# An adaptive-norm block in slots: another order of queries and output projection in each slot, the spike count's end in PSUM, and the engine loop written out

## The chip, the core and the metric

The kernel runs on one core of a Trainium2 chip. The metric is the device time of one execution in microseconds (us); lower is better. The engines are TensorE (PE in the profile; its weight loads are PEld), VectorE (DVE), ScalarE (ACT), GpSimd (POOL) and SyncE (SP), which only issues DMAs here.

## The reference

8 x 1024 tokens of 256 channels, float32. `c` gives six rows for each batch: shift, scale and gain of the attention stage (sa, ca, ga) and of the feed-forward stage (sb, cb, gb); the gains are held away from zero.

```
h = layernorm(x) * (1 + ca) + sa
q, v = h @ Wq.T, h @ Wv.T;  gate = silu(h @ Wg.T)
state[t] = lam[head] * state[t-1] + v[t]                  # within a batch
y = (layernorm(q * state) * gamma + beta) * gate
x1 = x + ga * (y @ Wo.T)
m = layernorm(x1) * (1 + cb) + sb
drive = relu(m @ Wfc.T)^2 @ Wproj.T                        # 256 -> 1024 -> 256
spikes = how often, in 5 steps, mem = 0.9 mem + drive - reset passes 1
out = x1 + gb * spikes / 5
```

## The kernel before, in words

The 8192 tokens are 16 tiles of T = 512 (NT = 16, two tiles a batch); a tile lies as [128 channels, 2 halves, 512 tokens]. The work is a pipeline of slots written by hand: slot s does stage S of tile s+4 (x's statistics), X of s+3 (x normalised and modulated to h), A of s+2 (values, scan, queries, gates, y), B of s+1 (output projection, x1, m), 0 of s (hidden layer and its projection), E of s-1 (spikes and result). Every engine has its own `slot(s, p)`, the order of its instructions; semaphores tie them. `slots` calls it for s = 0, 1 as written out code, for s = 2 to 11 in an engine loop of two slots an iteration, and for 12 to 16 written out again. A few tiles at the start and at the end are normalised token by token instead (`goes_back`, `turn_back`).

Each matrix product is three passes in float32r on a high and a low part (weights high and low times data high, weights high times data low), so one half of 128 output channels of a 256-channel input takes 6 matmuls of 512 columns (`product`). A slot of TensorE: hidden 0 to 7 (6 matmuls each, 48), project 0 to 7 (48), values, queries, gates and output projection (12 each), and the transposes of x1 and of y, 8 each, which give VectorE the tokens in rows for its statistics. The low parts are subtractions on VectorE (h_low, z_low, m_low) and on GpSimd (`low`, for the 8 hidden chunks); the high parts are copies on ScalarE (h_high, z_high, m_high, hidden_high).

PSUM has four tiles of [128, 1024]: fc_ps holds two hidden chunks in turn, drive the sum of all project chunks, and pair0 and pair1 take turns in the order values (0), output projection (1), queries (0), x1's transposes (1), gates (0), y's transposes (1). TensorE's order is hidden 0, 1, values, hidden 2, 3, attn_out, hidden 4, queries, x1_to_tokens, project 0, gates, y_to_tokens, hidden 5, project 1, hidden 6, project 2, hidden 7, project 3 to 7. project 0 waits for drive_read, queries for the scans (L1056), attn_out for z_hi and z_lo.

VectorE's order (L791): spike pass 0, gated, spike pass 1, 2, z_low, spike pass 3, 4, scan of both halves, last_residual, attn_residual, q_times_state, statistics of m, then x's centring and scaling, y's statistics, x's statistics, h_low, m normalised, y normalised, m_low. A spike pass (L689) compares drive with a threshold and adds to the count in spikes. The row statistics go through GpSimd (inverse_std), SP and DRAM (statistics_out, statistics_in) and come back over all partitions as rows_x, rows_m, rows_y. last_residual writes to result, which has two buffers as x1 has.

ScalarE (L504): for each hidden chunk relu, square, high; z_high between chunks 0 and 1; gating and modulate_x behind chunk 4, h_high behind chunk 5, modulate_m, m_high and affine_y behind chunk 7. GpSimd (L377): low 0 to 4, inverse_std m and y, low 5, inverse_std x, low 6, 7.

## Time and profile before

| | before |
|---|---|
| time, median of 3 runs | 612.72 us (611.8 to 612.97) |
| the profiled execution, its time | 612.71 us |
| its span in the profile | 610.9 us |
| mean granted clock of TensorE | 0.996 |
| TensorE busy | 590.7 us, 97%, 2664 matmuls |
| VectorE busy | 504.8 us, 83% |
| ScalarE busy | 370.5 us, 61% |
| GpSimd busy | 263.9 us, 43% |
| chain that ended last | TensorE 84%, VectorE 6%, DMA 3% |

The page gives busy times, the chain of work that ended last and the costliest groups. Shares are means over 17 slots and the stages before the first; the order of the work inside one slot is seen in the timeline, and what an engine stood still for in the table of waits. A matmul's row in the timeline overlaps the next one's; the starts tell the pace.

### The profile page before, as it was taken

How to read it: one execution, taken by the hardware profiler on the slowest of the kernel's cores; microseconds unless marked ns; L12 is line 12 of the kernel's file. 1: busy time of each engine (PE TensorE's matmuls, PEld its weight loads, DVE VectorE, ACT ScalarE, POOL GpSimd, SP SyncE). 2: the span in 40 equal slices, each digit the busy share in tenths (PEclk: the TensorE clock that was granted, in tenths of full speed). 3: DMA queues.
4: the chain of work that ended last, by engine and by line, in shares of the span. 5: the costliest groups of instructions: out<-in, count | busy, mean ns of one | idle time of the engine just before them, and what ended most of it. 6: DMA issues, size and time to landing. Idle time of an engine off the chain costs nothing.

```text
span 610.9 us, 8167 instructions
## 1 busy us (share of the span) xinstructions
PE 590.7 (97%) x2664; PEld 479.8 (79%) x2664; DVE 504.8 (83%) x872; ACT 370.5 (61%) x546; POOL 263.9 (43%) x235
## 2 busy tenths in 40 slices
PE   4979999999999999999999999999999999999995
PEld 4856878888888888888888888888888887888873
DVE  4888789798988979888797989889798886948397
ACT  3433775765747576574757657475765747657570
POOL 1453644534444453443445344444534443443460
PEclk9999999999999999999999999999999999999998
DMA  9322151332516124250522325052242403010000
GB/s 348 135 104 104 35 174 69 74 135 71 173 35 163 78 71 135 69 172 35 155 86 69 137 69 172 35 143 98 71 136 69 139 35 104 35 36 22 13 35 34
DMA packets 27828, 59.16 MB, mean 97 GB/s; under 512 B 13216, under 2 KB 13216, under 8 KB 27552
## 3 DMA queue, kind: packets, MB, share of 16 engines
q1 hardware_dynamic: 27520, 58.11, 29.7%
q10 hardware_dynamic: 288, 0.79, 0.3%
q8 instruction: 11, 0.18, 0.1%
q14 instruction: 9, 0.07, 0.1%
HBM read 50.34 MB, written 8.56 MB: 96 GB/s over the span
## 4 chain that ended last, share of the span: by engine, by line
PE 84%; DVE 6%; DMA 3%; POOL 1%; issue 1%; ACT 0%; SPq 0%
PE fc_ps L939 28%; PE drive L981 26%; PE pair L939 25%; PE pair L946 4%; DMA rows_y<-stat_rows_y 2%; DMA stat_rows_y<-moments_y 1%; DVE by_token L685 1%; DVE state L704 1%; DMA stat_rows_m<-moments_m 1%; DVE stats_y L639 0%; DVE spikes L784 0%; DVE stats_m L639 0%; DVE y L660 0%; DVE y L667 0%; DVE m_lo L741 0%
## 5 line engine op out<-in xcount | busy, mean ns | idle before, releaser
L374 POOL TENSOR_TENSOR sq_lo<-hidden_f,sq_hi 128x512 fp32r<-128x512 f32 x126 | 174.1, 1388 | 191.8 <-ACT sq_hi L445 189.7
L435 ACT ACTIVATE hidden_f<-fc_ps 128x512 f32<-128x512 f32 x128 | 76.1, 595 | 77.1 <-PE fc_ps L939 76.9
L981 PE MATMUL drive<-sq_hi,proj_hi 128*128 128x512 f32 x256 | 103.1, 403 | 0.1
L939 PE MATMUL fc_ps<-m_hi,fc_hi 128*128 128x512 f32 x256 | 102.8, 402 | 0.0
L981 PE MATMUL drive<-sq_lo,proj_hi 128*128 128x512 f32 x256 | 101.5, 396 | 0.0
L939 PE MATMUL fc_ps<-m_hi,fc_lo 128*128 128x512 f32 x256 | 101.5, 396 | 0.0
L981 PE MATMUL drive<-sq_hi,proj_lo 128*128 128x512 f32 x256 | 101.4, 396 | 0.0
L445 ACT ACTIVATE sq_hi<-hidden_f 128x512 fp32r<-128x512 f32 x128 | 80.8, 633 | 6.0 <-DVE hidden_f L765 2.2
L441 ACT ACTIVATE hidden_f<-hidden_f 128x512 f32<-128x512 f32 x124 | 78.3, 633 | 6.2
L939 PE MATMUL fc_ps<-m_lo,fc_hi 128*128 128x512 f32 x256 | 81.0, 398 | 0.9 <-DVE m_lo L741 0.9
L696 DVE SCALAR_TENSOR_TENSOR spikes<-drive,spikes 128x1024 f32<-128x1024 f32 x60 | 73.2, 1220 | 1.1
L939 PE MATMUL pair<-h_hi,qvg_hi 128*128 128x512 f32 x176 | 71.0, 403 | 0.5 <-DVE state L704 0.4
L939 PE MATMUL pair<-h_hi,qvg_lo 128*128 128x512 f32 x176 | 70.3, 399 | 0.0
L455 ACT ACTIVATE gate<-pair 128x1024 f32<-128x1024 f32 x14 | 14.4, 1025 | 82.0 <-PE pair L939 82.0
L939 PEld LDWEIGHTS fc_ps<-m_lo,fc_hi 128*128 128x128 f32 x256 | 48.0, 188 | 13.7 <-DVE m_lo L741 2.2
L981 PEld LDWEIGHTS drive<-sq_hi,proj_hi 128*128 128x128 f32 x256 | 48.4, 189 | 11.7 <-DVE sq_lo L769 0.8
L939 PEld LDWEIGHTS fc_ps<-m_hi,fc_hi 128*128 128x128 f32 x256 | 48.4, 189 | 11.5 <-ACT hidden_f L435 0.4
L981 PEld LDWEIGHTS drive<-sq_lo,proj_hi 128*128 128x128 f32 x256 | 48.2, 188 | 11.7
L939 PEld LDWEIGHTS fc_ps<-m_hi,fc_lo 128*128 128x128 f32 x256 | 48.3, 189 | 11.0
L981 PEld LDWEIGHTS drive<-sq_hi,proj_lo 128*128 128x128 f32 x256 | 48.3, 189 | 10.9
L939 PE MATMUL pair<-h_lo,qvg_hi 128*128 128x512 f32 x176 | 56.1, 400 | 0.0
L939 PEld LDWEIGHTS pair<-h_hi,qvg_hi 128*128 128x128 f32 x176 | 33.6, 191 | 9.2 <-DVE state L704 1.2
(117 smaller groups left out, 981.4 us busy)
## 6 DMA issues: line engine op xcount, KB each, us to landing
xt<-x_tok SPq DMA_DIRECT2D x16, 512.0 KB, 5.7
xc<-x_ch SPq DMA_DIRECT2D x16, 512.0 KB, 7.0
out_ch<-result SPq DMA_DIRECT2D x15, 512.0 KB, 2.7
h<-x_ch SPq DMA_DIRECT2D x14, 512.0 KB, 6.3
rows_x<-stat_rows_x SPq DMA_DIRECT2D x14, 512.0 KB, 4.8
rows_m<-stat_rows_m SPq DMA_DIRECT2D x14, 512.0 KB, 4.0
rows_y<-stat_rows_y SPq DMA_DIRECT2D x13, 512.0 KB, 4.2
hidden_f<-w_mod SPq DMA_DIRECT2D x3, 512.0 KB, 6.4
```

The lines of the kernel that those rows point to most:

```text
L374: nc.gpsimd.tensor_tensor(sq_lo[:, k, :], sq[:, k % SQ, :], sq_hi[:, k, :].bitcast(F32), ALU.subtract).then_inc(sq_lo_ready, 1)
L435: nc.scalar.activation(relu[:, k % RELU, :], half(fc_ps, k % 2), ACT.Relu).then_inc(relu_ready, 1)
L441: nc.scalar.activation(sq[:, k % SQ, :], relu[:, k % RELU, :], ACT.Square).then_inc(sq_ready, 1)
L445: nc.scalar.activation(sq_hi[:, k, :], sq[:, k % SQ, :], ACT.Copy).then_inc(sq_hi_ready, 1)
L455: nc.scalar.activation(gate[:, :, :].rearrange("p h t -> p (h t)"), g_sums(s)[:, :], ACT.Silu).then_inc(gate_ready, 1)
L685: last = nc.vector.tensor_scalar(by_token[:, order % 2, c, :], source, moments[k][:, 0, c:c + 1], moments[k][:, 1, c:c + 1], ALU.subtract, ...
L696: last = nc.vector.scalar_tensor_tensor(count, drive[:, :], THETA[k], count, ALU.is_gt, ALU.add)
L704: nc.vector.tensor_tensor_scan(state[:, a, k, :], lam[:, k:k + 1].to_broadcast([P, T]), half(VV, k), state[:, 1 - a, k, T - 1:T] if a else ...
L939: last = nc.tensor.matmul(out, w[:, columns:columns + P], x, start=i == 0, stop=i == n - 1)
L946: last = nc.tensor.transpose(out[:, c * D + k * P:c * D + (k + 1) * P], source[:, k, :].rearrange("q (p c) -> q c p", c=C)[:, c, :], ident ...
L981: last = nc.tensor.matmul(half(drive, j), w[:, k, j * P:(j + 1) * P], x[:, k, :], start=k == 0 and i == 0, stop=k == F - 1 and i == 2)
```

## The change

- The queries come right behind the values, and the output projection right behind the queries; hidden 2 and 3 follow, then x1's transposes, hidden 4, gates, project 0, y's transposes, and the rest as before.
- The PSUM tiles: values pair0, queries pair1, output projection pair0, x1's transposes pair0, gates pair1, y's transposes pair0. So attn_out waits for both scans. For tile 2, whose queries are computed ahead of slot 0 in pair0, it waits for y_ready.
- VectorE: spike pass 0, 1, gated, 2, scan of half 0, z_low, scan of half 1, q_times_state, spike pass 3, attn_residual, spike pass 4, last_residual; x's statistics ahead of y's, x's and y's moments, h_low; m normalised, m_low, y normalised.
- Spike pass 4 writes the count to drive (PSUM); last_residual reads it there and writes in place of x1, which has four buffers; result is gone, and project 0 waits for result_ready in place of drive_read.
- ScalarE: square 0 ahead of z_high, high 0 behind it; h_high ahead of chunk 5. GpSimd: inverse_std m ahead of low 4, inverse_std x behind low 7. SP: the store stands between statistics_out and statistics_in of m.
- All 17 slots are written out; there is no engine loop.

```diff
...
-        x1 = sb("x1", [P, 2, H, T])
+        RING = 4
+        x1 = sb("x1", [P, RING, H, T])
...
-        result = sb("result", [P, 2, H, T])
...
-        proj_done, spike_step, drive_read, result_ready = map(
-            sem, ("proj_done", "spike_step", "drive_read", "result_ready"))
+        proj_done, spike_step, result_ready = map(sem, ("proj_done", "spike_step", "result_ready"))
         def wait(engine, semaphore, value):
...
-        LOOP = (1, (NT - S) // 2)
         def slots(engine, slot):
-            for s in range(0, 2 * LOOP[0]):
-                slot(s, s % 2)
-            with engine.Fori(*LOOP) as i:
-                for p in range(2):
-                    slot(i * 2 + p, p)
-            for s in range(2 * LOOP[1], NT - E):
-                slot(s, s % 2)
+            for s in range(0, NT - E):
+                slot(s, s % RING)
...
-            return fc_ps if isinstance(s, int) and s < 0 else QQ
+            return fc_ps if before(s) else pair[0] if starts(s) else pair[1]
+        def g_sums(s):
+            return drive if before(s) else pair[1]
+        def o_sums(s):
+            return pair[1] if before(s) else pair[0]
+        def x1_tokens(s):
+            return pair[1] if before(s) else pair[0]
         def y_tokens(s):
-            return drive if isinstance(s, int) and s == -1 else TA
+            return pair[1] if isinstance(s, int) and s == -2 else drive if before(s) else pair[0]
-        def g_sums(s):
-            return drive if isinstance(s, int) and s < 0 else GG
         def half(ap, k):
...
             def statistics_in(k, t):
+            def store(t, r):
+                q = r % 2
+                if isinstance(t, int) and t == NT - 1:
+                    for k in range(H):
+                        sp.wait_ge(result_ready, t + 1 + k)
+                        sp.dma_start(channels(out_ch, t)[:, k, :], x1[:, r, k, :]).then_inc(stored[q], 16)
+                else:
+                    wait(sp, result_ready, t + 1)
+                    sp.dma_start(channels(out_ch, t), x1[:, r, :, :]).then_inc(stored[q], 16)
             def load_modulation(i):
...
+                if live(s, E):
+                    store(s + E, (p + E) % RING)
+                if live(s, B) and not goes_back("m", s):
...
             def slot(s, p):
-                    for k in range(5):
+                    for k in range(4):
+                if live(s, 0):
+                    low(s, 4)
-                if live(s, S):
-                    inverse_std("x", s + S)
+                if live(s, S):
+                    inverse_std("x", s + S)
...
-                if starts(s):
+                if live(s, 0):
+                    hidden_square(s, 0)
+                if live(s, B) and not last_z:
-                    hidden_relu(s, 1)
-                    for part in (hidden_square, hidden_high):
-                        for k in range(2):
-                            part(s, k)
-                else:
-                    if live(s, 0):
-                        hidden(s, 0)
-                    if live(s, B) and not last_z:
-                        z_high(s)
-                    if live(s, 0):
-                        hidden(s, 1)
+                if live(s, 0):
+                    hidden_high(s, 0)
+                    hidden(s, 1)
...
-                if live(s, 0):
-                    hidden(s, 5)
-                if live(s, X):
-                    hidden(s, 6)
-                    hidden(s, 7)
+                    for k in range(5, F):
+                        hidden(s, k)
...
-                source = x1[:, (p + B) % 2, i, :] if k == "m" else NORM[k][:, i, :]
+                source = x1[:, (p + B) % RING, i, :] if k == "m" else NORM[k][:, i, :]
...
-                    wait(dve, spike_step, (STEPS - 1) * t + k)
-                    last = nc.vector.scalar_tensor_tensor(count, drive[:, :], THETA[k], count,
-                                                          ALU.is_gt, ALU.add)
-                last.then_inc(spike_step if k < STEPS - 1 else drive_read, 1)
+                    wait(dve, spike_step, STEPS * t + k)
+                    last = nc.vector.scalar_tensor_tensor(count if k < STEPS - 1 else drive[:, :], drive[:, :],
+                                                          THETA[k], count, ALU.is_gt, ALU.add)
+                last.then_inc(spike_step, 1)
             def scan(s, p, halves=range(H)):
...
             def last_residual(s, p):
-                t, q = s + E, (p + E) % 2
-                wait(dve, drive_read, t + 1)
-                wait(dve, stored[q], 16 * (t // 2) if isinstance(t, int) else (t - q) * 8)
+                t, r = s + E, (p + E) % RING
+                wait(dve, spike_step, STEPS * (t + 1))
-                    last = nc.vector.scalar_tensor_tensor(result[:, q, k, :], spikes[:, k, :],
-                                                          at(GAIN_B, k, s, p, E), x1[:, q, k, :],
+                    last = nc.vector.scalar_tensor_tensor(x1[:, r, k, :], half(drive, k),
+                                                          at(GAIN_B, k, s, p, E), x1[:, r, k, :],
             def attn_residual(s, p):
-                t, r = s + B, (p + B) % 2
-                wait(dve, xc_in[r], 16 * (t // 2 + 1) if isinstance(t, int) else (t - r) * 8 + 16)
-                wait(dve, result_ready, t - 1)
+                t, r, q = s + B, (p + B) % RING, (p + B) % 2
+                wait(dve, xc_in[q], 16 * (t // 2 + 1) if isinstance(t, int) else (t - q) * 8 + 16)
+                wait(dve, stored[q], 16 * (t // 2 - 1) if isinstance(t, int) else (t - q) * 8 - 16)
-                    last = nc.vector.scalar_tensor_tensor(x1[:, r, k, :], half(WO, k),
-                                                          at(GAIN_A, k, s, p, B), xc[:, r, k, :],
+                    last = nc.vector.scalar_tensor_tensor(x1[:, r, k, :], half(o_sums(s), k),
+                                                          at(GAIN_A, k, s, p, B), xc[:, q, k, :],
             def q_times_state(s, p):
-                if isinstance(s, int) and s < 0:
-                    dve.wait_ge(scanned, H * (t + 1))
+                wait(dve, scanned, H * (t + 1))
...
             def last_spikes(s, p):
...
-                            dve.wait_ge(spike_step, (STEPS - 1) * (t + j) + k)
-                            last = nc.vector.scalar_tensor_tensor(spikes[:, j, :], half(drive, j), theta,
-                                                                  spikes[:, j, :], ALU.is_gt, ALU.add)
-                        last.then_inc(spike_step if k < STEPS - 1 else drive_read, 1)
-                    dve.wait_ge(drive_read, t + j + 1)
-                    nc.vector.scalar_tensor_tensor(result[:, q, j, :], spikes[:, j, :], at(GAIN_B, j, s, p, E),
-                                                   x1[:, q, j, :], ALU.mult, ALU.add).then_inc(result_ready, 1)
+                            dve.wait_ge(spike_step, STEPS * (t + j) + k)
+                            last = nc.vector.scalar_tensor_tensor(
+                                spikes[:, j, :] if k < STEPS - 1 else half(drive, j), half(drive, j), theta,
+                                spikes[:, j, :], ALU.is_gt, ALU.add)
+                        last.then_inc(spike_step, 1)
+                    dve.wait_ge(spike_step, STEPS * (t + j + 1))
+                    nc.vector.scalar_tensor_tensor(x1[:, r, j, :], half(drive, j), at(GAIN_B, j, s, p, E),
+                                                   x1[:, r, j, :], ALU.mult, ALU.add).then_inc(result_ready, 1)
             def slot(s, p):
...
-                elif live(s, B):
+                if live(s, E):
+                    spike_pass(s, 1)
+                if live(s, B) and not last_z:
-                    spike_pass(s, 1)
+                if live(s, A) and not starts(s):
+                    scan(s, p, [0])
+                if live(s, A) and not starts(s):
+                    scan(s, p, [1])
+                if live(s, A):
+                    wait(dve, z_lo_ready, s + B + 1)
+                    q_times_state(s, p)
+                if live(s, B):
+                    attn_residual(s, p)
+                if live(s, E):
-                if live(s, A) and not starts(s):
-                    scan(s, p)
-                if live(s, E):
-                if live(s, B):
-                    attn_residual(s, p)
-                if live(s, A):
-                    q_times_state(s, p)
...
+                if live(s, S):
+                    stats_of("x", s, p)
+                if live(s, S):
+                    stats_settled("x", s)
+                    moments_of("x")
+                if live(s, A):
-                    nc.vector.tensor_copy(settled[:, :], minus_half[:, 0:1])
-                if live(s, S):
-                    stats_of("x", s, p)
-                    stats_settled("x", s)
-                if live(s, S):
-                    moments_of("x")
+                if live(s, B):
+                    m_low(s, p)
-                if live(s, B):
-                    m_low(s, p)
...
             def project(s, k, halves=range(H)):
-                    wait(pe, drive_read, s)
+                    wait(pe, result_ready, s)
...
-                    product(half(WO, k), parts, k * P,
+                    product(half(o_sums(s), k), parts, k * P,
...
             def slot(s, p):
-                    last_slot(s, p)
+                    last_slot(s, p % 2)
-                if live(s, 0):
-                    hidden(s, p, 0)
-                    hidden(s, p, 1)
+                q = p % 2
+                if live(s, 0):
+                    hidden(s, q, 0)
+                    hidden(s, q, 1)
+                    wait(pe, stats_ready["m"], s + B)
-                if live(s, 0):
-                    hidden(s, p, 2)
-                    hidden(s, p, 3)
+                    wait(pe, gate_ready, s + A)
+                    queries(s, p)
+                    if live(s, A):
+                        wait(pe, scanned, H * (s + A + 1))
+                    if starts(s):
+                        pe.wait_ge(y_ready, s + A + 1)
-                    hidden(s, p, 4)
-                if live(s, A) and not starts(s):
-                    wait(pe, scanned, H * (s + A + 1))
-                    queries(s, p)
-                if live(s, B) and live(s, A):
+                    hidden(s, q, 2)
+                    hidden(s, q, 3)
+                if live(s, B):
-                    project(s, 0)
+                    hidden(s, q, 4)
+                if live(s, 0):
+                    project(s, 0)
-                    wait(pe, stats_ready["m"], s + B + 1)
+                    pe.wait_ge(stats_ready["m"], s + B + 1)
-                    hidden(s, p, 5)
-                if live(s, B) and not live(s, A):
-                    x1_to_tokens(s, p)
-                if live(s, 0):
-                    project(s, 1)
-                    hidden(s, p, 6)
-                    project(s, 2)
-                    hidden(s, p, 7)
+                    for k in range(5, F):
+                        hidden(s, q, k)
+                        project(s, k - 4)
-                if live(s, 0):
-                    project(s, 3)
```

## Rows read from the trace of the kernel before

**Rows 1.** Chain that ended last, in time: start us, us, engine, tile, line, count.

```profile
124.36 2.81 PE fc_ps L939 x12
...
160.01 2.81 PE fc_ps L939 x12
...
480.83 2.81 PE fc_ps L939 x12
```

**Rows 2.** Table of waits, TensorE: us in total, times, longest us.

```profile
PE fc_ps L939 <- DVE m_lo L741: 0.9, 2, 0.6
```

**Rows 3.** Timeline, weight loads: start us, us, engine, line, operation, out<-in, count, [idle before].

```profile
203.70 0.19 PEld L939 LDWEIGHTS pair<-z_hi,wo_hi 128*128 128x128 f32 x1
...
230.91 0.19 PEld L939 LDWEIGHTS fc_ps<-m_hi,fc_hi 128*128 128x128 f32 x1
```

**Rows 4.** Timeline, VectorE, slots 3 and 4.

```profile
204.11 2.32 DVE L704 TENSOR_TENSOR_SCAN state<-per_channel,pair 128x512 f32<-128x512 f32 x2
...
223.28 1.25 DVE L660 TENSOR_TENSOR m<-x,rows_m 128x512 f32<-128x512 f32 x2
...
227.42 1.89 DVE L660 TENSOR_TENSOR y<-y,rows_y 128x512 f32<-128x512 f32 x2 [1.68 <-DMA rows_y<-stat_rows_y]
...
229.23 1.28 DVE L667 TENSOR_TENSOR y<-y,rows_y 128x512 f32<-128x512 f32 x2
...
230.43 1.21 DVE L741 TENSOR_TENSOR m_lo<-m,m_hi 128x1024 fp32r<-128x1024 f32 x1
...
231.57 1.21 DVE L693 TENSOR_SCALAR spikes<-drive 128x1024 f32<-128x1024 f32 x1
```

**Rows 5.** Timeline, ScalarE, slot 3.

```profile
199.02 1.05 ACT L498 ACTIVATE z_hi<-y 128x1024 fp32r<-128x1024 f32 x1
...
227.69 1.06 ACT L480 ACTIVATE m_hi<-m 128x1024 fp32r<-128x1024 f32 x1
```

**Rows 6.** Timeline, GpSimd, slot 3.

```profile
199.19 1.30 POOL L374 TENSOR_TENSOR sq_lo<-hidden_f,sq_hi 128x512 fp32r<-128x512 f32 x1 [6.67 <-ACT sq_hi L445]
...
225.38 2.78 POOL L374 TENSOR_TENSOR sq_lo<-hidden_f,sq_hi 128x512 fp32r<-128x512 f32 x2
```

**Rows 7.** Timeline, VectorE and TensorE, at the start of slot 13.

```profile
516.75 1.22 DVE L741 TENSOR_TENSOR m_lo<-m,m_hi 128x1024 fp32r<-128x1024 f32 x1
...
517.02 0.40 PE L939 MATMUL fc_ps<-m_hi,fc_lo 128*128 128x512 f32 x1
...
518.02 0.73 PE L939 MATMUL fc_ps<-m_lo,fc_hi 128*128 128x512 f32 x2 [0.61 <-DVE m_lo L741]
...
518.59 0.40 PE L939 MATMUL fc_ps<-m_hi,fc_hi 128*128 128x512 f32 x1
```

**Rows 8.** Lines of VectorE by shape: count | busy us, mean ns | idle before us.

```profile
L714 DVE SCALAR_TENSOR_TENSOR result<-spikes,mod,x 128x512 f32<-128x512 f32 x30 | 36.0, 1242 | 0.1
...
L725 DVE SCALAR_TENSOR_TENSOR x<-pair,mod,xc 128x512 f32<-128x512 f32 x32 | 22.6, 747 | 6.2 <-PE pair L939 2.7 <-DVE result L714 1.9 <-issue 1.3
```

**Rows 9.** Timeline, slot 0: TensorE's weight loads, VectorE, ScalarE.

```profile
57.61 0.19 PEld L939 LDWEIGHTS fc_ps<-m_hi,fc_lo 128*128 128x128 f32 x1
...
59.19 1.23 DVE L747 TENSOR_TENSOR y<-y,gate 128x1024 f32<-128x1024 f32 x1 [0.55 <-ACT y L485]
...
59.47 0.60 ACT L435 ACTIVATE hidden_f<-fc_ps 128x512 f32<-128x512 f32 x1 [0.32 <-PE fc_ps L939]
```

**Rows 10.** Timeline, slot 15: VectorE, TensorE's weight loads, ScalarE.

```profile
587.34 2.46 DVE L714 SCALAR_TENSOR_TENSOR result<-spikes,mod,x 128x512 f32<-128x512 f32 x2
...
587.63 0.19 PEld L981 LDWEIGHTS drive<-sq_hi,proj_hi 128*128 128x128 f32 x1
...
594.41 0.60 ACT L435 ACTIVATE hidden_f<-fc_ps 128x512 f32<-128x512 f32 x1 [0.53 <-PE fc_ps L939]
```

**Rows 11.** Page, DMA issues: tile<-tensor, count, KB each, us to landing.

```profile
xc<-x_ch SPq DMA_DIRECT2D x16, 512.0 KB, 7.0
...
out_ch<-result SPq DMA_DIRECT2D x15, 512.0 KB, 2.7
```

37 lines of the change are left out of this document (14 added, 23 removed).

## The prediction

> **What bounds the kernel now.** I read the chain of waits first. From slot 1 on it is almost nothing but TensorE: twelve matmuls take 2.81 us, 0.234 us each. Slot 2 begins at 124.36, slot 3 at 160.01, slot 12 at 480.83: 35.65 us for slot 2 and 320.82 us for the nine behind it, 35.65 us each [rows 1]. A slot has 144 big matmuls (33.7 us) and 16 small transposes (the other 1.9 us), so TensorE is dense in every one of them. Then the table of waits: once the slots run, TensorE waited for VectorE's m_lo in two places, 0.9 us of idleness together [rows 2]. So hardly anything can be gained, for the change leaves all matmuls in. It can win these two waits, and it can lose wherever it makes TensorE wait. The question is when each new wait is answered, and this needs VectorE's clock in a slot.
>
> **Slot clock.** L is the moment when TensorE begins the first weight load of a slot. One L is 230.91, the one before it is 35.65 earlier, 195.27. The output projection's first weight load is then at L+8.43 (203.70) [rows 3], behind 36 matmuls (hidden 0 to 3, values). After the change 36 matmuls stand ahead of it again (hidden 0, 1, values, queries), so it is due at L+8.43 again.
>
> **The new wait, the term that decides.** The sums of the output projection now go to pair[0], where the values lie, so attn_out waits for both scans. Before, the scans were waited for by the queries alone, and ended (204.11 + 2.32) long before those came. Now VectorE must have done, ahead of the end of scan 1: spike passes 0, 1, gated, spike pass 2, scan 0, z_low, scan 1.
>
> When does it start? m_low now stands ahead of y's normalisation, and it needs m_hi from ScalarE. m_hi ends at 227.69+1.06 = 228.75, 2.16 us ahead of the next slot's L [rows 5]. It hangs on hidden 7, whose place before the end of the slot isn't changed. VectorE used the time before it for y (centred from 227.42, scaled from 229.23, then m_lo at 230.43, spike pass 0 at 231.57, L+0.66) [rows 4]. After the change: m_low from L-2.1, the next instruction 1.14 later (230.43 to 231.57) at L-0.9, y centred in 1.18 (the pair's 1.25 less the overlap of 0.07), scaled in 1.20 (229.23 to 230.43): spike pass 0 starts at L+1.45, 0.8 us later than now. The idle time that VectorE had ahead of y (it waited for y's rows) now lies ahead of m_low, where nothing of the next slot can use it.
>
> From there with 1.14 a step (an instruction of 1.21 us with the next one overlapping): spike pass 1 waits for pass 0 and starts 1.24 later, L+2.69; gated L+3.83; spike pass 2 L+4.97; scan 0 L+6.11; z_low L+7.23 (a scan is 1.2 us, two in 2.32 [rows 4]); scan 1 L+8.37, end L+9.6.
>
> What does that cost TensorE? In slot 13 m_lo ended at 516.75+1.22 = 517.97 and the matmul went at 518.02, 0.05 later. Its weight load was due at 517.02; three starts later stands 518.59, 1.57 us instead of 0.70: lost 0.87 [rows 7]. So a late release costs (release - due time - 0.13). Here: 9.6 + 0.05 - 8.43 - 0.13 = 1.1 us a slot.
>
> **GpSimd in the way of z_low.** z_low reads two tiles of SBUF. An instruction of that kind, y's centring, took 1.89 us where GpSimd's low 7 ran until 225.38+2.78 = 228.16, and m's centring, of the same size, 1.25 without one: 0.64 more for 0.74 of overlap [rows 4, 6]. Now z_low falls cleanly between low 0 (199.19 to 200.49) and low 1. After the change: gated ends at L+5.05, z_high takes 1.05 [rows 5] to L+6.1, hidden_high 0 then 0.6 to L+6.7, and low 0 runs from there for 1.30 [rows 6], to L+8.05. z_low at L+7.23 meets it for 0.8 us: 0.7 us more, and scan 1 ends at L+10.3. Lost: 1.8 us a slot. Bounds: without any hindrance 1.1; the residual's slowdown (1242 ns on average over 30 with low subtractions beside it, against 747 ns for the like form with one input in PSUM [rows 8]), 1.66 times, gives 0.8 more (1.9). I take the 0.7 of y's centring, which is the nearest: VectorE came second there as here.
>
> The Trainium skill has a rule for this (SBUF — State Buffer, section "Who interferes with whom"): a VectorE instruction with two SBUF inputs and a GpSimd instruction that reads SBUF exclude each other, the one that starts first holds the port for its whole length. By it z_low would begin at L+8.05 and the loss be 1.9 us a slot instead of 1.8; the trace agrees with it within 0.1 us (0.64 against 0.74).
>
> Slots 1 to 13 have both stages: 13 x 1.8 = +23.4 us. It doesn't build up: all of the slot behind attn_out is shifted together, m_hi too.
>
> **The rest.**
> - Slot 0: tile 2's queries lie in pair[0], so here attn_out waits for y_ready, which VectorE's product of queries and state gives, behind z_low. gated ends at 59.19+1.23 = 60.42; ScalarE has relu 0 from 59.47 and now square 0 ahead of z_high, so z_hi is ready at 61.8; z_low from 61.85, one step of 1.12 to the moments of x, 0.3 to q_times_state, at 63.3, end 64.5. Due: second weight load 57.61 + 11 x 0.234 = 60.2. Lost 64.5 + 0.05 - 60.2 - 0.13 = 4.2 [rows 9]. Before, attn_out came two products later and waited for z alone.
> - m_low ahead of y gives back the two waits for m_lo: -0.87 (the start of slot 13, [rows 7]) and -0.6 (that of slot 1: 0.3 of the 0.9 us of idleness [rows 2], and the same 0.3 on top that slot 13 shows): -1.5.
> - Last slot: project 0 now waits for the residual, not for the spike count alone. The count is done at 587.34, the weight load due at 587.63; with the count in PSUM the residual takes 1.41 for its pair (2 x 0.747 less overlap [rows 8]), until 588.75: 1.1 us lost. It lands at the end, for ScalarE's last relu at 594.41 waits for TensorE [rows 10]. +1.1.
> - Residual from PSUM, in place: 2.46 becomes 1.41 us [rows 8, 10], one us of VectorE a slot. It now ends about 6.7 us behind scan 1 and project 0 is due 10.8 us behind it (the output projection, hidden 2 to 4 and the gates, 42 matmuls, and x1's transposes), so it is worth 0. The pass that writes PSUM isn't in the trace: by the rows it costs between 0.2 us less than the pass now (two residual halves with PSUM as a source, 1.41 less an overlap) and 1.66 times as much (0.8 more); under the same cover in the slots, bare once in the last slot and at half size twice in the tail: -0.4 to +1.6 in all. I take 0.
> - settled copy, x's statistics ahead of y's, h_low after both: VectorE waits there for y's transposes and for h_hi anyway: 0.
> - SP: the store goes behind the m statistics and ahead of their way back, 0.35 us of issue and up to 2.7 us of transfer [rows 11] in front of rows_m. x1's transposes come 1.4 us earlier against the slot's end (one hidden product fewer stands ahead of them), and m's normalisation has about 1 us of room: its first half is done at 223.28 + 1.18 + 0.7 = 225.2 [rows 4], and modulate_m starts 1.5 us ahead of m_hi, at 226.2 [rows 5]. Worst case 0.35+2.7-1.4-1.0 = 0.6 us a slot, taken 0. If that cover is gone, m_hi and all of VectorE's chain come later by it.
> - GpSimd: inverse_std x goes behind low 7, so rows_x and the three loads behind it in SP's queue go out some 3 to 4 us later, up to L+3. xc lands 7.0 us after that [rows 11], L+10; attn_residual wants it at L+12.6. 0.
> - Values wait for an older stats_ready and queries for an older gate_ready: both long given. 0.
> - No engine loop: the loop runs slots 2 to 11, and they are exactly as long as the work of TensorE in them [rows 1]: 0, see rival 5.
>
> Sum: 23.4 + 4.2 - 1.5 + 1.1 = +27.2 us. The profiled execution took 612.71 us (span 610.9, 1.8 around it), the median of the three runs is 612.72: 612.7 + 27.2 = 639.9.
>
> **Rivals.**
> 1. *GpSimd doesn't meet z_low* (ScalarE later, or the engines slip past each other): 1.1 us a slot, 14.3 + 3.8 = 630.8. For it: z_low and low 0 are only 0.5 us apart at the start. 15%.
> 2. *VectorE isn't held by m_low* (m_hi comes sooner, or y's rows are what matters): then spike pass 0 could start near L+0.66 as now, and 0.3 to 1.0 us a slot is lost: 620 to 629, say 625. Against it: m_hi stands behind three hidden chunks of ScalarE. 8%.
> 3. *More hindrance*: z_low meets low 1 too (due at about L+8.6), or the m rows come 0.6 us late behind the store: 2.4 us and more a slot, 647.7 to 654. 13%.
> 4. *The other side*: faster. VectorE's seven steps take 8.15 us. If they ended at L+8.5, TensorE would never ask too early; with slot 0's and the last slot's waits hidden too (y_ready by 60.3) the two waits for m_lo (-1.5) would be all that is left: 611.2. It decides from a start of the chain at L+0.35 on, and in the present trace the chain starts at L+0.66. Against it: 1.1 us too much in every slot already before any hindrance. 3%.
> 5. *The loop costs something today*, and the slots written out get shorter. The ten slots of the loop are 35.65 us each, and so much is the sum of their matmuls and transposes [rows 1], so this can give nothing while TensorE waits elsewhere; with rival 4's chain it gives its 611 again. Counted with it, 1%. The Trainium skill (Runtime: NRT & Kernel Launch, section "Instruction fetch mechanics") says that a taken branch breaks the sequential prefetch of code; the trace shows no such stall on TensorE.
>
> **How the numbers follow.** Forecast (1.4 to 2.2 us a slot, 635 to 645): 60%. Rival 1 15%, rival 2 8%, rival 3 13%, rivals 4 and 5 together 4%. Range 626 to 648: it leaves out half of rival 2, the upper part of rival 3, and 4 and 5. A measurement of this kernel tells 0.2%, 1.2 us, from no change. Faster by more 0.03, within it 0.02, slower by more 0.95.
>
> **What would show it.** Right: TensorE waits for state (the scans) at the output projection in slots 1 to 13, 1.5 to 2 us each, and slots 37.4 us apart; one wait of some 4 us for y in slot 0; z_lo at about 1.9 us in place of 1.2; spike pass 0 some 1.4 us behind the first weight load; VectorE idle for ScalarE's m_hi in every slot; no more wait for m_lo. Wrong: slots 35.65 us apart, or TensorE waiting for rows, x1 or the store instead of the scans.

## The result and the profile after

The changed kernel takes 641.10 us (median of four runs, 639.94 to 643.9), the kernel before 612.42 us (median of four; the 612.72 of the forecast was that of three of them): ratio 1.0478, interval 1.0449 to 1.0506. So it is 28.7 us slower; forecast were 27.2 (639.9). The trace is of the longest of the four runs, 643.9 us (span 642.1), 31.2 us more than the profiled execution of before (612.71).

The page of the changed kernel, its span, part 1, the granted clock in part 2, and the shares of the chain in part 4:

```profile
span 642.1 us, 7413 instructions
...
PE 597.6 (93%) x2664; PEld 482.1 (75%) x2664; DVE 510.4 (79%) x858; ACT 372.4 (58%) x546; POOL 266.5 (42%) x235
...
PEclk9999899999999999999999999999999999899999
...
PE 47%; DVE 33%; ACT 9%; DMA 3%; POOL 1%; issue 1%
```

TensorE has the same 2664 matmuls, but a third of the chain that ended last is now VectorE's. Two slices of the clock show an 8: those are two places where TensorE ran at the lower level for some microseconds. Table of waits of the changed kernel (in total, times, longest):

```profile
DVE m_lo L740 <- ACT m_hi L490: 42.7, 16, 8.8
...
DVE m L661 <- DMA rows_m<-stat_rows_m: 34.2, 13, 3.2
...
PE pair L941 <- DVE state L705: 21.5, 14, 2.9
...
PE pair L941 <- DVE y L734: 3.6, 1, 3.6
...
PE drive L983 <- DVE x L714: 0.8, 1, 0.8
```

The waits for m_lo of [rows 2] are gone. TensorE waits for the scans (state) in slots 1 to 13 (the fourteenth wait, 0.4 us, lies ahead of slot 0 and is there before too), and once each for y (slot 0) and for the residual (last slot). VectorE waits for m_hi in every slot. In the chain that ended last, the output projection of slots 0, 1, 2, 12 and 13 (start, duration):

```profile
64.18 5.46 PE pair L941 x12
...
104.19 3.08 PE pair L941 x12
...
141.62 3.08 PE pair L941 x12
...
515.85 3.07 PE pair L941 x12
554.62 4.62 PE pair L941 x12
```

From slot 1 to slot 12 a slot takes (515.85 - 104.19) / 11 = 37.42 us, 1.77 more than the 35.65 of [rows 1]. Slot 13 comes 38.77 behind slot 12, and its twelve matmuls take 4.62 us, those of slot 0 5.46, where the others take 3.08.

Slot 4 closely ([rows 3 to 6] are of slots 4 and 5, if one counts from [rows 1]; their headings say 3 and 4). Its first weight load is at L = 206.05. Timelines of the changed kernel: VectorE, GpSimd, and TensorE's weight loads and matmuls (to be held against [rows 4], [rows 6], [rows 3] and [rows 7]):

```profile
203.97 1.23 DVE L740 TENSOR_TENSOR m_lo<-m,m_hi 128x1024 fp32r<-128x1024 f32 x1 [2.20 <-ACT m_hi L490]
205.12 1.28 DVE L661 TENSOR_TENSOR y<-y,rows_y 128x512 f32<-128x512 f32 x2
206.32 1.28 DVE L668 TENSOR_TENSOR y<-y,rows_y 128x512 f32<-128x512 f32 x2
207.53 1.21 DVE L694 TENSOR_SCALAR spikes<-drive 128x1024 f32<-128x1024 f32 x1
...
213.31 1.89 DVE L750 TENSOR_TENSOR z_lo<-y,z_hi 128x1024 fp32r<-128x1024 f32 x1
215.12 1.21 DVE L705 TENSOR_TENSOR_SCAN state<-per_channel,pair 128x512 f32<-128x512 f32 x1
```

```profile
212.82 1.29 POOL L382 TENSOR_TENSOR sq_lo<-hidden_f,sq_hi 128x512 fp32r<-128x512 f32 x1 [8.65 <-ACT sq_hi L455]
```

```profile
216.38 0.19 PEld L941 LDWEIGHTS pair<-z_hi,wo_hi 128*128 128x128 f32 x1 [1.89 <-DVE state L705]
```

Spike pass 0 starts at L+1.48 (forecast 1.45), z_low at L+7.26 (7.23), low 0 at L+6.77 (6.7), so z_low meets low 0 and takes 1.89 us; scan 1 ends at 216.33, L+10.28 (10.3). The weight load was due at L+8.43 = 214.48 and went at 216.38, 0.05 behind the scan; less the 0.13 of the formula, 1.77 us are lost.

The account of the 31.2 us:

- thirteen slots at 1.77: +23.0 (forecast 23.4)
- slot 0: +6.4 (4.2): 3.8 for the pause with its restart, and 2.6 at the lower clock (5.46 - 3.08 = 2.4 for these twelve matmuls, 0.2 for the next ones)
- slot 13: +1.35 more pause than the other slots, and 4.62 - 3.08 = 1.54 of clock (neither forecast)
- the two waits for m_lo: -1.5 (-1.5)
- last slot and end: +0.6 (1.1)
- before the slots begin: -0.25. This need not be the change's doing: the stretch ahead of slot 0 differs by up to 1.8 us between the profiled executions (last section).

Together 31.15.

### The profile page after: what moved, and what is told of

The parts are those of the page before. It is cut to its first block, busy times and chain, and to the rows that moved or that the text cites. A ratio compares the mean times of both kernels' runs of the same rounds, so it can differ in the third digit from the quotient of the medians.

```text
span 642.1 us, 7413 instructions
## 1 busy us (share of the span) xinstructions
PE 597.6 (93%) x2664; PEld 482.1 (75%) x2664; DVE 510.4 (79%) x858; ACT 372.4 (58%) x546; POOL 266.5 (42%) x235
## 4 chain that ended last, share of the span: by engine, by line
PE 47%; DVE 33%; ACT 9%; DMA 3%; POOL 1%; issue 1%
PE fc_ps L941 18%; PE pair L941 13%; PE drive L983 12%; DVE spikes L697 5%; DVE state L705 5%; PE pair L948 4%; DVE z_lo L750 4%; ACT m L483 3%; DVE y L746 3%; DVE spikes L694 3%; DVE m_lo L740 2%; DVE y L668 2%; DVE y L661 2%; ACT m_hi L490 2%; DMA rows_m<-stat_rows_m 2%; DMA stat_rows_m<-moments_m 1%
## 5 line engine op out<-in xcount | busy, mean ns | idle before, releaser
L941 PE MATMUL fc_ps<-m_hi,fc_hi 128*128 128x512 f32 x256 | 104.2, 407 | 0.0
L983 PE MATMUL drive<-sq_hi,proj_hi 128*128 128x512 f32 x256 | 101.7, 397 | 0.8 <-DVE x L714 0.8
L661 DVE TENSOR_TENSOR m<-x,rows_m 128x512 f32<-128x512 f32 x28 | 28.2, 1048 | 34.2 <-DMA rows_m<-stat_rows_m 34.2
L697 DVE SCALAR_TENSOR_TENSOR spikes<-drive,spikes 128x1024 f32<-128x1024 f32 x45 | 54.9, 1219 | 0.6
L740 DVE TENSOR_TENSOR m_lo<-m,m_hi 128x1024 fp32r<-128x1024 f32 x16 | 19.6, 1225 | 42.7 <-ACT m_hi L490 42.7
```

The source lines that it names most:

```text
L661: nc.vector.tensor_tensor(NORM[k][:, i, :], source, rows[k][:, 0, :], ALU.subtract)\
L697: last = nc.vector.scalar_tensor_tensor(count if k < STEPS - 1 else drive[:, :], drive[:, :], THETA[k], count, ALU.is_gt, ALU.add)
L740: nc.vector.tensor_tensor(m_lo[:, r, :, :], m[:, :, :], m_hi[:, r, :, :].bitcast(F32), ALU.subtract).then_inc(m_lo_ready, 1)
L941: last = nc.tensor.matmul(out, w[:, columns:columns + P], x, start=i == 0, stop=i == n - 1)
L983: last = nc.tensor.matmul(half(drive, j), w[:, k, j * P:(j + 1) * P], x[:, k, :], start=k == 0 and i == 0, stop=k == F - 1 and i == 2)
```

## The experiments

Each is an edit of the changed kernel ("after") or of the kernel before, timed beside the kernel before; the ratios are to that one.

**1. m_low back behind y's normalisation (after).**

```diff
-                if live(s, B):
-                    m_low(s, p)
                 if live(s, A) and not goes_back("y", s):
                     normalise("y", s, p)
+                if live(s, B):
+                    m_low(s, p)
```

> The changed kernel with one edit on VectorE: m_low goes back behind y's normalisation. Theory (the wait for the scans, its first part VectorE's late start): in the changed kernel spike pass 0 starts at L+1.48 (207.53, L being 206.05) because m_low waits for m_hi. Undone, VectorE normalises y as soon as its rows land and the chain starts at about L+0.66 as in the kernel before; gated, z_high and low 0 move with it, so z_low is still hindered. TensorE's loss falls from 1.77 to about 0.95 us a slot, 13 slots: -10.7 us, and a wait for m_lo of 0.3 to 0.6 us may come back in slots 1 and 13. Time about 630 to 632. Rival (the start is set by y's rows or by the projection's end, not by m_low): 640 to 641. Rival (the loss is the order of TensorE itself, not VectorE's chain): 641.

629.69 us (628.65 to 629.88), ratio 1.0269 (1.0251 to 1.0287): 11.4 us faster than after, 0.3 below the forecast's lower end. VectorE in one slot of it:

```profile
202.72 1.21 DVE L740 TENSOR_TENSOR m_lo<-m,m_hi 128x1024 fp32r<-128x1024 f32 x1
204.16 1.22 DVE L694 TENSOR_SCALAR spikes<-drive 128x1024 f32<-128x1024 f32 x1 [0.24 <-PE drive L983]
...
209.96 1.89 DVE L750 TENSOR_TENSOR z_lo<-y,z_hi 128x1024 fp32r<-128x1024 f32 x1
```

Nothing waits for m_hi ahead of spike pass 0 now; the pass waits for TensorE's last projection itself, 0.24 us. z_lo still meets GpSimd. The pauses are 0.47 to 0.96 us instead of 1.5. A slot takes (542.11 - 103.76) / 12 = 36.53 us, so the order of m_low is worth 0.89 us a slot, where the clock of the slot said 0.8.

**2. GpSimd's low 0 out of z_low's way (after).** ScalarE does hidden_high 0 behind square 1:

```diff
                 if live(s, 0):
-                    hidden_high(s, 0)
-                    hidden(s, 1)
+                    for part in (hidden_relu, hidden_square):
+                        part(s, 1)
+                    for k in range(2):
+                        hidden_high(s, k)
```

> The changed kernel with one edit on ScalarE: hidden_high 0 stands behind square 1 instead of ahead of relu 1, some 1.3 us later; nothing else is touched. Theory (z_low and GpSimd's low 0 get in each other's way): low 0 now starts at about L+8.1 and z_low, from L+7.26, comes first and takes 1.2 us instead of 1.75 to 1.89; scan 1 ends 0.6 us sooner, TensorE's loss falls from 1.77 to about 1.15 us a slot. 13 slots: -8 us, time about 632 to 634. Rival (z_low is long for itself since ScalarE or TensorE read beside it): z_low stays at 1.8, time 641.

635.52 us (635.09 to 636.93), ratio 1.0368 (1.035 to 1.0385). z_lo by shape (count | busy, mean ns | idle before), first in after, then here:

```profile
L750 DVE TENSOR_TENSOR z_lo<-y,z_hi 128x1024 fp32r<-128x1024 f32 x16 | 27.8, 1736 | 0.5 <-ACT z_hi L508 0.5
```

```profile
L752 DVE TENSOR_TENSOR z_lo<-y,z_hi 128x1024 fp32r<-128x1024 f32 x16 | 19.3, 1204 | 0.5 <-ACT z_hi L508 0.5
```

The hindrance is gone and a slot that isn't late takes 36.72 us, 0.70 less, which is the prediction's 0.7. Over thirteen slots that would be 9.1 us, the time fell by 5.6 (to 632 to 634 was expected): in this trace slots 6 and 13 pause for 2.21 and 2.34 us where the others have 0.76 to 0.89, and behind the second the clock falls (twelve matmuls 4.53 us). The mechanism held, the sum did not.

**3. Slot 0's output projection in the other bank (after),** so that it waits neither for y_ready nor for the scans; the wait for y_ready moves ahead of x1's transposes:

```diff
-            return pair[1] if before(s) else pair[0]
+            return pair[1] if before(s) or starts(s) else pair[0]
...
-                    if live(s, A):
+                    if live(s, A) and not starts(s):
                         wait(pe, scanned, H * (s + A + 1))
-                    if starts(s):
-                        pe.wait_ge(y_ready, s + A + 1)
                     attn_out(s, p)
...
+                if starts(s):
+                    pe.wait_ge(y_ready, s + A + 1)
                 if live(s, B):
                     x1_to_tokens(s, p)
```

> The changed kernel with slot 0 alone changed: its output projection goes to pair1, so that it doesn't wait for y_ready; the wait for y_ready stands ahead of x1's transposes. Theory: the pause of 3.59 us that TensorE shows at 64.18 falls to z_hi's 1.3 to 1.5 us plus 0.4 for z_lo, so 2.2 us less; and since in the profiled execution the granted clock was 0.50 from 64.0 to 69.7 behind that pause, twelve matmuls taking 5.46 us in place of 2.81, the stretch at the lower level goes too: 2.7 us more. Time 636 to 637 against 641 without the edit. Rival (the clock's fall has nothing to do with the pause): only the 2.2 us, time 639.

640.89 us (639.1 to 644.36), ratio 1.0458 (1.0424 to 1.0493): no gain that can be told, where 4 to 5 us were expected. But its chain of waits has it. Slots 1, 2 and 11:

```profile
100.16 3.07 PE pair L941 x12
138.94 4.61 PE pair L941 x12
...
478.42 4.37 PE pair L941 x12
```

From the queries ahead of slot 0 (52.17) to slot 1 are 47.99 us, where after has 104.19 - 51.21 = 52.98: 5.0 gained. Slots 2 and 11 give it back, with pauses of 2.88 and 2.95 us and the lower clock behind each. So the number of late slots varies between executions, and runs that spread over 5 us can't show a gain of 4. Experiment 7 asks where they come from, 10 and 11 take them out and repeat this one.

**4. The kernel before without its engine loop.**

```diff
-            for s in range(0, 2 * LOOP[0]):
+            for s in range(0, NT - E):
                 slot(s, s % 2)
-            with engine.Fori(*LOOP) as i:
-                for p in range(2):
-                    slot(i * 2 + p, p)
-            for s in range(2 * LOOP[1], NT - E):
-                slot(s, s % 2)
```

> The kernel before with all slots written out, no engine loop, nothing else. Theory: ten loop slots of 35.65 us are just the sum of their matmuls and transposes, so 612.4, ratio 0.999 to 1.001. Rival (the loop costs jumps and code fetches): faster by up to 1.3 us, the five issue gaps of 0.26 us on VectorE, if they counted. Rival (straight code makes an engine wait for its instructions): slower.

613.37 us (612.44 to 615.13), ratio 1.0012 (0.9999 to 1.0024). The loop costs nothing that can be told, and its absence gives nothing.

**5. Edits 1, 2 and 3 together (after).**

> The changed kernel with three edits together: m_low behind y's normalisation, hidden_high 0 behind square 1, slot 0's output projection in pair1 without the wait for y. Alone, the first took the slot from 37.42 to 36.4 to 36.8 us, the second to 36.71. Theory (both are parts of one chain to the end of scan 1, whose whole is 8.1 us from spike pass 0 on): they add, the chain ends at about L+8.8, TensorE loses 0.1 to 0.4 us a slot. With slot 0's 1.2 us, the last slot's 0.6 and 1 us for what came with the slots written out: 616 to 620. Rival (the second edit needs the late start, since low 0 otherwise comes before z_low all the same): 0.7 us a slot more, 625 to 628.

616.41 us (615.42 to 616.5), ratio 1.005 (1.0035 to 1.0065): 24.7 of the 28.7 us are back. Singly the three gave 11.4 + 5.6 + 0.2 = 17.2; together more. In its trace no slot is late and the clock doesn't fall while the slots run (its granted clock is 0.998, after's 0.990), and a slot takes (528.75 - 99.25) / 12 = 35.79 us, 0.14 more than before. So of the 1.77 us that a slot lost, the edits 1 and 2 together give back 1.63.

**6. The count in PSUM, the result in place and the ring of x1 (before, written out),** without the new order. The last pass and the residual:

```diff
-                    last = nc.vector.scalar_tensor_tensor(count, drive[:, :], THETA[k], count,
+                    last = nc.vector.scalar_tensor_tensor(count if k < STEPS - 1 else drive[:, :], drive[:, :],
+                                                          THETA[k], count,
...
-                    last = nc.vector.scalar_tensor_tensor(result[:, q, k, :], spikes[:, k, :],
-                                                          at(GAIN_B, k, s, p, E), x1[:, q, k, :],
+                    last = nc.vector.scalar_tensor_tensor(x1[:, r, k, :], half(drive, k),
+                                                          at(GAIN_B, k, s, p, E), x1[:, r, k, :],
```

> The kernel before, slots written out, with one part of the change alone: the last spike pass writes the count to PSUM, the residual reads it there and writes in place of x1 (four buffers), project 0 waits for result_ready. TensorE's order, banks and VectorE's order are the old ones. Theory: the residual's pair takes 1.41 us instead of 2.46, and nothing waits for it in the slots; the last slot's project 0 now waits 0.8 us as in the changed kernel. 613.4 + 0 to 0.8, so 613.4 to 614.3. Rival (VectorE's microsecond was worth something, m_lo or y comes sooner): 612 to 613. Rival (writing PSUM slows the pass or TensorE): slots above 35.65 us.

613.38 us (612.48 to 614.19), ratio 1.0008 (0.9999 to 1.0017). The upper end of the interval is 1.0 us, of the 28.7. This half of the change is worth nothing that can be told, either way, and the loss lies in the rest of the change, the order.

**7. The store behind m's statistics in SP's queue (after).**

```diff
-                if live(s, E):
-                    store(s + E, (p + E) % RING)
                 if live(s, B) and not goes_back("m", s):
                     statistics_in("m", s + B)
+                if live(s, E):
+                    store(s + E, (p + E) % RING)
```

> The changed kernel with the store issued behind the way back of m's statistics, not between the two. In the changed kernel's profiled execution the 4 KB way out took 1.6 us in most slots (228.91 to 230.49) and 3.6 in slot 12 (528.38 to 531.97), the store of 512 KB having been issued 0.4 us behind it; m_hi came 1.3 us late there, TensorE stood 2.87 us in slot 13, and its clock fell to 0.50 behind that. Theory: the store is what delays it. Then no slot from 1 on has a pause above 1.8 us, VectorE's wait for rows_m (34.2 us in 13) falls to some 15 to 25, and the time is 638 to 639.5, with a spread of the runs below 1.5 us. Rival (the way out is slow now and then whatever is behind it): pauses of 2.2 to 3 us remain in one or two slots, 641.

645.17 us (643.08 to 649.08), ratio 1.0544 (1.051 to 1.0578): slower than after, and one slot still pauses for 2.83 us, so the theory that the store makes slots late fell. A late slot in this run, SP's queue and VectorE:

```profile
117.52 0.38 SPq L282 DMA_DIRECT2D stat_rows_m<-moments_m  x1
...
120.16 0.33 SPq L287 DMA_DIRECT2D rows_m<-stat_rows_m  x1
```

```profile
124.65 2.40 DVE L661 TENSOR_TENSOR m<-x,rows_m 128x512 f32<-128x512 f32 x2 [3.13 <-DMA rows_m<-stat_rows_m]
```

No store stands between the two DMAs, and the small one still took 2.6 us. The kernel before says it more clearly: there the store has landed some 5 us before the small DMA is issued, which takes 3.17 us in slot 12 all the same. In slots 2, 4, 6, 8 and 11 it takes 1.55 to 1.58 us in every profiled execution of every version, in the other slots up to 12 between 1.6 and 3.6. So its length follows the slot and doesn't need the store; what it meets in the slow slots no run isolates. Why the median of this order is 4 us above that of after is open too: the two profiled executions are alike (643.47 and 643.9), the slower runs have no trace. The store's landing went from 4.0 to 6.4 us.

**8. m_low ahead of y in the kernel before (written out).** The edit is that of 1, the other way.

> The kernel before, slots written out, with m_low ahead of y's normalisation, nothing else of the change. Theory: there the scans have room (they end at L+11.2, the queries ask at L+12.6), so a chain that starts 0.8 us later costs nothing, and the waits of TensorE for m_lo (three in the written out kernel, 0.9 us of idleness, 1.5 to 1.8 us with the restart) are gone: 611.6 to 612.3, ratio 0.998 to 0.999. Rival (the later start costs here too): slots longer than 35.65 us, 615 or more.

615.11 us (613.65 to 617.7), ratio 1.0033 (1.002 to 1.0046): expected was a small gain on the kernel before, and it is 0.3% slower (experiment 4, the same without the edit, has 1.0012, and its interval touches this one). TensorE has no wait for m_lo any more, but others:

```profile
DVE m_lo L736 <- ACT m_hi L475: 44.9, 16, 4.9
...
PE pair L934 <- DVE state L699: 1.7, 4, 0.5
```

Three of the four are in slots (0.34 to 0.47 us each): the scans are now late for the queries. These are slots 1, 8 and 13, each behind a slot in which m's passes met low 6 and 7 most (scaling 3.50 us for its pair in two of them, in the third centring 1.90 and scaling 2.38, in place of 1.25 and 1.28). With m_low first, a late m delays y, the spikes and the scans too. So m_low first gives its waits back at a higher price elsewhere, in the old order too.

**9. Two pauses made by hand (before, written out),** to read the clock: in slot 5 the output projection waits for both scans, in slot 9 for the residual.

```diff
+                if s == 5:
+                    wait(pe, scanned, H * (s + A + 1))
+                if s == 9:
+                    wait(pe, result_ready, s)
                 if live(s, B):
                     attn_out(s, p)
```

> The kernel before, slots written out, with two pauses made for TensorE: in slot 5 the output projection also waits for the scans (a pause of about 2.6 us), in slot 9 for result_ready (about 4.9 us). It measures what a single pause costs beyond its own length. Theory (a pause of this length is followed by a stretch at the lower of the two clock levels): matmuls 0.43 us apart for 2 to 5 us behind each, so 7.5 us of pauses and 2 to 5 us more, 623 to 626. Rival (the clock's fall at 64 and 555 us in the changed kernel had another cause): 0.234 us apart right behind the pause, 621.

624.41 us (623.43 to 625.4, two runs), ratio 1.0184 (1.0159 to 1.021). TensorE in the chain behind the two pauses, and stretches behind the second (us, busy of PE, PEld, DVE, ACT, POOL, granted clock, DMA share, GB/s):

```profile
243.62 3.08 PE pair L934 x12
...
391.72 5.10 PE pair L934 x12
```

```profile
394.00:396.00 2.00, 2.00 (x6) 1.60 (x5) 0.75 (x1) 0.00 (x0) 0.00 (x0) 0.50 0.00 0
396.00:398.00 2.00, 2.00 (x9) 1.58 (x9) 0.75 (x1) 0.00 (x0) 0.00 (x0) 0.94 0.00 0
398.00:400.00 2.00, 2.00 (x10) 1.59 (x10) 0.00 (x0) 1.67 (x3) 0.00 (x0) 1.00 0.00 0
```

Behind the pause of 2.79 us the clock stayed, behind that of 4.82 it fell to 0.50 of full speed (1.2 GHz of 2.4) until about 396: 2.0 us more for twelve matmuls. The time is the one expected (623 to 626), with one fall and not two.

**10. GpSimd's low 6 waits until m is normalised (after).** In after m's passes (centring and scaling) meet low 6 and 7, and a late rows_m is paid more than once. A wait takes that away:

```diff
+                    if live(s, B) and not goes_back("m", s):
+                        wait(pool, normed["m"], H * (s + B - FIRST["m"]) + H)
                     for k in range(6, F):
                         low(s, k)
```

> The changed kernel with one edit on GpSimd: low 6 (and so low 7) waits until m is centred and scaled. In the changed kernel and its variants a slot now and then is 1.3 us longer: rows_m lands some tenths of a us later, m's centring then takes 2.2 to 2.4 us for its pair in place of 1.29 and the scaling 2.4 as well, each behind one of the two low subtractions, m_hi comes 1.3 us late, m_low and the whole chain too, TensorE stands 2.9 us instead of 1.5. Moving the store didn't help (slot 2 still had 2.83). Theory (the low subtractions turn a small delay into a large one): with them held back no slot has a pause above 1.9 us, except slot 0 with its 3.6, and the time is 637.5 to 639.5, below the 641.1 of the changed kernel, with the runs within 1.5 us. Rival (rows_m itself comes over 1 us late then): pauses of 2.5 us and more remain, 641.

640.99 us (640.89 to 641.16), ratio 1.0455 (1.0436 to 1.0473). m's two passes by shape, in after and here:

```profile
L661 DVE TENSOR_TENSOR m<-x,rows_m 128x512 f32<-128x512 f32 x28 | 28.2, 1048 | 34.2 <-DMA rows_m<-stat_rows_m 34.2
...
L668 DVE TENSOR_TENSOR m<-m,rows_m 128x512 f32<-128x512 f32 x28 | 23.4, 876 | 0.0
```

```profile
L663 DVE TENSOR_TENSOR m<-x,rows_m 128x512 f32<-128x512 f32 x28 | 18.1, 688 | 34.2 <-DMA rows_m<-stat_rows_m 34.2
...
L670 DVE TENSOR_TENSOR m<-m,rows_m 128x512 f32<-128x512 f32 x28 | 18.0, 685 | 0.0
```

Slots 1 to 13 now pause for 1.45 to 1.53 us each, none is late, and the four runs lie within 0.27 us where those of after spread over 4. rows_m comes no sooner (the wait is 34.2 us in both). So late slots come from m's passes meeting GpSimd when rows_m is late. The median is that of after all the same, where a gain of 1.6 to 3.6 us was expected. By ratio, each to the kernel before timed beside it, it is 0.23% less, 1.4 us, and the intervals overlap. The trace shows no price of the guard in the slots: one takes (553.25 - 104.49) / 12 = 37.40 us, after's 37.42. It has 2.9 us less than after's (span 639.2 against 642.1) though its queries ahead of slot 0 came 1.4 us later, for a reason that has nothing to do with the guard (last section).

**11. Experiment 10 with the edit of 3.**

> The kernel e10 with slot 0's edit of e3 on top (output projection of slot 0 to pair1, no wait for y). e3 alone had 5.0 us less between the last work ahead of slot 0 and slot 1's output projection in its profiled execution, but its runs lay between 639.1 and 644.4 like those of the changed kernel, with two slots of 2.9 us of pause. Theory (that edit is worth 2.7 us of pause and 2.3 us of the lower clock behind it, hidden in e3 by the slots with late m): 4 to 5 us less than e10. Rival (TensorE's time won in slot 0 is lost again by slot 1, since m comes no sooner): the same as e10 within 1 us.

636.72 us (636.16 to 637.6), ratio 1.0384 (1.0364 to 1.0404): 4.3 us faster than 10. Without the late slots the term of slot 0 shows: its pause is 0.90 us where 10 has 3.60, and no clock falls.

**12. The guard of 10 in the kernel before.**

> The kernel before, with its loop, and GpSimd's low 6 held back until m is scaled. There m's scaling took 3.49 us in slot 0 and 2.38 in slot 12 in place of 1.28, behind low subtractions, and TensorE waited for m_lo at the start of slots 1 and 13, 0.6 and 0.87 us. Theory: both waits go, 611.0 to 612.0, ratio 0.998. Rival (low 6 and 7 come too late for project 6 and 7, or y's centring is hit in m's place and the chain of the next slot starts later): 612.7 or more.

614.42 us (613.18 to 615.76), ratio 1.0024 (1.0014 to 1.0034). Expected was a small gain. m's scaling is short everywhere now, and TensorE's wait for m_lo at slot 13 has shrunk below what the table of waits lists, with one of 0.45 us left at slot 1. But low 6 and 7 now run later into y's passes (y's centring takes 1181 ns on average, against 925), which stand ahead of m_low, and the weight loads that need m_lo wait more often, first before, then here:

```profile
PEld fc_ps L939 <- DVE m_lo L741: 2.2, 3, 1.0
```

```profile
PEld fc_ps L941 <- DVE m_lo L743: 3.6, 9, 0.9
```

The guard costs 1.5 us (0.24%) where there is little to save. In the traces it costs 0.7 us from the queries ahead of slot 0 to the end (560.1 against 559.4); the other half stays unexplained. No version tried here beats the kernel before.

## Why the prediction was right, and where it wasn't

The bound and the main term held. TensorE was dense, the new wait for the scans decides, and it costs 1.77 us a slot (forecast 1.8, of these 1.1 from the chain and 0.7 from GpSimd). Experiments 1 and 2 take the two causes away one by one: without the hold by m_low 0.89 us a slot come back, without GpSimd's hindrance 0.70, and both together (experiment 5) 1.63. The spike pass, z_low, low 0 and scan 1 stood within 0.07 us of the forecast clock. The time came out 1.2 us above the forecast, inside the range; the loss, 28.7 against 27.2, 1.5 us above.

The rule of the Trainium skill that was weighed (SBUF — State Buffer, section "Who interferes with whom") would have z_low wait until low 0 is through; here low 0 ends at 214.11 and z_low, begun at 213.31, takes 1.89 us in place of 1.20, which is 0.69 more for an overlap of 0.80. Rule and row differ by 0.1 us, and the slot's 1.77 lies nearer to the row.

Point by point:

- *Slot 0, 4.2 us.* The pause was right, its consequence was missing. The step took the pause alone; behind it TensorE ran at the lower clock and lost 2.6 us more. Together 6.4.
- *The step "it doesn't build up", 13 equal slots.* It held in twelve of the thirteen. In slot 13 rows_m came late. SP's queue and VectorE of the changed kernel there:

```profile
528.38 0.38 SPq L282 DMA_DIRECT2D stat_rows_m<-moments_m  x1
528.80 0.47 SPq L297 DMA_DIRECT2D out_ch<-x  x1
531.97 0.32 SPq L287 DMA_DIRECT2D rows_m<-stat_rows_m  x1
```

```profile
535.49 2.39 DVE L661 TENSOR_TENSOR m<-x,rows_m 128x512 f32<-128x512 f32 x2 [3.23 <-DMA rows_m<-stat_rows_m]
537.80 2.38 DVE L668 TENSOR_TENSOR m<-m,rows_m 128x512 f32<-128x512 f32 x2
```

  An ordinary slot of the changed kernel, 7 slots earlier:

```profile
273.26 2.38 DVE L661 TENSOR_TENSOR m<-x,rows_m 128x512 f32<-128x512 f32 x2 [2.93 <-DMA rows_m<-stat_rows_m]
275.57 1.28 DVE L668 TENSOR_TENSOR m<-m,rows_m 128x512 f32<-128x512 f32 x2
```

  So one of the two pairs meets GpSimd in every slot of the changed kernel from 0 to 12, where the forecast had both at 1.25 ([rows 4]). That ate the room of 1 us that the step counted on for m. In the late slot both pairs take 2.4 us, and m_hi, m_low and the scans follow. It needs little: the centring starts 19.64 us behind the output projection here (535.49 - 515.85) and 19.46 in the ordinary slot (273.26 - 253.80). The profiled executions of experiments 2, 3 and 7 have five more late slots, and in these too both pairs are long, as in no slot of these four traces that was on time. The forecast had priced lateness of m once (0.6 us a slot at worst, taken 0) and not what GpSimd makes of it. That experiment 10 has no late slot shows this mechanism. What starts it is the trip of m's statistics to memory and back, 7.11 us from the first issue to the centring here (the way out 3.6) and 6.93 in the ordinary slot (2.3); the way out is long in slot 12 without the store too (experiment 7).
- *Clock.* It is the missing term. Falls are 2.6 and 1.54 us of the 31.2. A late slot with its fall is worth 1.35 + 1.54 = 2.9 us, and with late slots gone the runs no longer spread (experiment 10). The forecast's formula (release less due time less 0.13) is right only where the clock stays.
- *Last slot, 1.1 us.* Mis-sized: TensorE waits for the residual for 0.8 us as it should, but the end came only 0.6 later. Two waits of TensorE for sq_lo behind it in the tail of before, 0.8 us together, have vanished. A loss at one place near the end was carried to the end without asking what stood behind it.
- *Two waits for m_lo, -1.5.* Held in after. Experiment 8 shows that it is no net gain of m_low's order: with TensorE's old order the kernel gets 0.2% slower by it, if anything.
- *Residual from PSUM and the pass that writes it, 0; the loop, 0.* Held: 1.0008 and 1.0012. The pass that writes PSUM took 1222 ns on average, the others 1219, so its bounds of -0.4 to +1.6 shrink to nearly nothing (in experiment 6 it took 1232, the others 1218).
- *Rival 1 (GpSimd doesn't meet z_low)* was refuted by the 16 z_lo of 1736 ns on average; made true in experiment 2 it gave 635.5 instead of 630.8. *Rival 2* was refuted by the 42.7 us of waits for m_hi; made true in experiment 1 it gave 629.7 instead of 625. Both prices were too low: experiment 2 had two late slots in its trace, and both kept slot 0's fall of the clock, which no rival priced. *Rival 3*, m's rows late behind the store, came true in one slot of thirteen, and not by the store. *Rival 4* was refuted by the pause in every slot. *Rival 5*: refuted by experiment 4. The Trainium skill (Runtime: NRT & Kernel Launch, section "Instruction fetch mechanics") says that a taken branch breaks the sequential prefetch of code; a kernel with its loop and one without it can't be told apart here.

The right total owes something to luck: 1.35 + 1.54 + 2.6 us of missing terms in the profiled execution, against 0.4 + 0.4 + 0.5 + 0.25 us of terms taken too large (the slots, slot 0's pause, the tail, the start). The median lies 2.8 us under the profiled execution, as much as one late slot with its fall; the runs near it have no trace, so this stays an estimate.

## What to carry to other kernels

Where one engine is dense, lay out the clock of the engine that feeds it, relative to the start of a slot, and ask of each new wait when its answer comes; an instruction put first in a queue costs what it waits for, not what it takes. An instruction that waits should stand behind all work that is ready. And price a pause of TensorE twice: its own length, and a possible fall of the clock behind it, whose spread between runs hides the gains of other edits until it is taken out.

## What was not expected of the hardware

- The clock: behind pauses of TensorE of up to 2.0 us it never fell. Of seven between 2.2 and 2.95 us it fell behind four (2.34, 2.87, 2.88, 2.95) and not behind 2.21, 2.79 and 2.83. Behind five of 3.6 and one of 4.82 it always fell. A fall showed as a granted clock of 0.50 for 3.4 to 6.8 us, part of it still in the pause, and cost 1.3 to 2.6 us. A stretch of the changed kernel behind slot 0's pause:

```profile
66.00:68.00 2.00, 2.00 (x6) 1.59 (x5) 0.75 (x1) 0.00 (x0) 0.81 (x1) 0.50 0.01 0
...
70.00:72.00 2.00, 2.00 (x10) 1.62 (x9) 0.43 (x1) 0.68 (x2) 0.00 (x0) 1.00 0.07 29
```

- The start: ahead of slot 0 the profiled executions differ by up to 1.8 us, whatever the kernel (the last queries there start at 51.21 us in after, 51.46 in before, 53.00 in experiment 12). Matmuls of 512 columns are 0.43 us apart at first and 0.23 from some moment on, 18.7 us in after, 19.2 in before, about 22 in experiment 12. Before, then experiment 12:

```profile
19.45 0.39 PE L939 MATMUL pair<-h_hi,qvg_hi 128*128 128x512 f32 x1
```

```profile
19.49 0.63 PE L941 MATMUL pair<-h_hi,qvg_lo 128*128 128x512 f32 x1
```

  0.43 is the spacing seen at a granted clock of 0.50 behind slot 0's pause; the clock column itself reads 1.00 in this stretch, so the lower level is inferred from the spacing here. 1.3 of the 1.54 us between the two traces arise there.
- Twelve matmuls behind a pause take 3.08 us in place of 2.81 even where the clock holds.
- The small DMA of m's moments into memory, always of the same size, took between 1.6 and 3.6 us from issue until its answer could be sent, short and long in nearly the same slots in all versions.
- VectorE writing its result into PSUM costs it next to nothing (1222 against 1219 ns, in experiment 6 1232 against 1218). Reading two tiles of SBUF beside GpSimd's subtractions does: m's centring takes 1048 ns on average where it meets them, 688 where it can't.
